# A local attention reordered around values by tokens, with the keys' inverse norms applied on GpSimd

**Trace summary.** One profiled execution on the slowest core, in us unless ns is written; L12 is line 12 of the kernel. 1 busy time (PEld: TensorE's weight loads), 2 busy tenths in 40 slices (PEclk: granted clock), 3 DMA queues, 4 the chain that ended last, 5 costly groups with the idle time before them and its releaser, 6 DMA issues.

```text
span 9103.4 us, 232053 instructions
## 1 busy us (share of the span) xinstructions
PE 7004.0 (77%) x98208; PEld 4314.5 (47%) x98208; DVE 5273.5 (58%) x6596; ACT 3497.1 (38%) x4729; POOL 2960.1 (33%) x2408
## 2 busy tenths in 40 slices
PE   7868888888886657887888888667766688887876
PEld 2235555555553215555555555455544344444434
DVE  7967777777774447777777777232223254344541
ACT  6845555555553005555555555100001122332221
POOL 0046565665652226665656555000000000000000
PEclk8878888888887768888888888555556777777776
DMA  0011110110100000101111010000000000000001
GB/s 14 1 35 30 31 33 28 33 35 29 35 28 25 0 18 25 35 28 35 33 28 35 26 33 28 5 0 0 0 0 20 31 1 1 1 0 0 0 10 41
DMA packets 46817, 180.46 MB, mean 20 GB/s; under 512 B 9744, under 2 KB 10000, under 8 KB 43536
## 3 DMA queue, kind: packets, MB, share of 16 engines
q1 hardware_dynamic: 45840, 166.30, 5.9%
HBM read 64.56 MB, written 1.05 MB: 7 GB/s over the span
## 4 chain that ended last, share of the span: by engine, by line
PE 40%; DVE 7%; issue 7%; ACT 7%; DMA 1%; POOL 1%; DVEq 0%; ACTq 0%; POOLq 0%; SPq 0%
PE ps L716 4%; PE ps L1359 4%; PE ps L1642 3%; PE ps L750 3%; PE ps L1672 3%; PE ps L629 2%; PE ps L664 2%; ACT b_sq L776 2%; PE ps L1691 1%; PE ps L2027 1%; PE ps L742 1%; PE ps L2057 1%; DVE g_rec L1454 1%; PE ps L1309 1%; ACT b_kt L785 1%
## 5 line engine op out<-in xcount | busy, mean ns | idle before, releaser
L580 POOL TENSOR_TENSOR b_sp<-b_raw,b_tab 128x512 f32<-128x512 f32 x768 | 1421.3, 1882 | 159.7 <-ACT b_raw L774 119.7
L716 PE MATMUL ps<-b_pt,b_v 32*64 32x32 f32 x24576 | 698.9, 247 | 180.1 <-issue 179.7
L716 PE MATMUL ps<-b_pt,b_vp 32*64 32x32 f32 x24576 | 685.2, 254 | 186.3 <-issue 185.2
L888 DVE TENSOR_TENSOR b_a<-b_raw,b_tab 128x1024 f32<-128x1024 f32 x384 | 583.6, 1520 | 370.9 <-ACT b_raw L774 370.6
L716 PEld LDWEIGHTS ps<-b_pt,b_vp 32*64 32x64 f32 x24576 | 628.5, 158 | 345.9 <-issue 344.1
L555 POOL TENSOR_TENSOR b_p<-b_p,b_st 128x512 f32<-128x512 f32 x384 | 418.2, 1110 | 1074.9 <-DVE b_st L949 977.9
L988 POOL COPY g_ws<-g_w 128x384 f32 x16 | 8.1, 509 | 2285.6 <-DVE resid L1473 2284.1
L716 PEld LDWEIGHTS ps<-b_pt,b_v 32*64 32x64 f32 x24576 | 650.8, 165 | 181.4 <-issue 181.0
L1733 ACT ACTIVATE g_pr<-ps 128x512 f32<-128x512 f32 x704 | 366.6, 601 | 838.5 <-PE ps L1672 770.6
L664 PE MATMUL ps<-b_kt,b_qt 64*32 64x64 f32 x24576 | 320.2, 243 | 440.6 <-ACT b_kt L788 366.5
L774 ACT COPY b_raw<-ps 128x1024 f32<-128x1024 f32 x384 | 389.8, 1015 | 638.2 <-PE ps L629 636.5
(11 more groups left out here) (335 smaller groups left out, 14740.8 us busy)
## 6 DMA issues: line engine op xcount, KB each, us to landing
b_vp<-b_v SPq DMA_DIRECT2D x192, 384.0 KB, 3.5
b_vp<-b_v SPq DMA_DIRECT2D x192, 128.0 KB, 3.4
m_w<-in_wexp SPq DMA_DIRECT2D x32, 578.0 KB, 4.5
b_wqkv<-in_watt SPq DMA_DIRECT2D x12, 1536.0 KB, 6.8
b_wf<-in_wffn SPq DMA_DIRECT2D x12, 537.5 KB, 4.3
b_wo<-in_watt SPq DMA_DIRECT2D x12, 512.0 KB, 4.6
b_rot<-in_rot SPq DMA_DIRECT2D x2, 1024.0 KB, 5.1
c_gather<-in_gather SPq DMA_DIRECT2D x1, 2048.0 KB, 10.6
```

Source lines behind the costliest of these rows:

```text
L580: m = nc.gpsimd.tensor_tensor(out[:, :, c, :], raw[:, :, 1 - c, :], sin, ALU.mult)
L716: m = nc.tensor.matmul(k.ps[64 * r:64 * r + 64, BANK * (t.pv + j) + 32 * a8:BANK * (t.pv + j) + 32 * a8 + 32], v[rows, 128 * a8 + 64 * r:1 ...
L888: nc.vector.tensor_tensor(out, src, cos, ALU.mult).then_inc(s.t_cos, 1)
```

**Old kernel.**

- median of three executions: 9113.79 us (9100.87 to 9116.95)
- the profiled execution: 9105.22 us, span 9103.4 us
- mean granted clock of TensorE: 0.765
- TensorE matmuls, busy: 7004.0 us (77%)
- VectorE, busy: 5273.5 us (58%)
- ScalarE, busy: 3497.1 us (38%)
- GpSimd, busy: 2960.1 us (33%)

**Task.**

```python
def attn_layer(x, Wqkv, qs, ksc, Wo):
    q, k, v = split_heads(x @ Wqkv)                 # 16 heads of 64
    q = l2norm(q) * qs
    k = l2norm(k) * ksc
    q = q * cos * scale + rotate_half(q) * sin * scale
    k = k * cos * inv + rotate_half(k) * sin * inv
    out = local_attention(q, k, v)                  # 32 queries see 64 keys: own window and the one before
    return merge_heads(out) @ Wo

def ffn_layer(x, g, bln, W1, b1, W2, b2):
    xn = (x - mu) / jnp.sqrt(var + 1e-05) * g + bln
    a, gate = jnp.split(xn @ W1 + b1, 2, -1)
    return a * jax.nn.gelu(gate, approximate=False) @ W2 + b2

for i in range(6):
    x = attn_layer(shift_tokens(x), ...) + x
    x = ffn_layer(shift_tokens(x), ...) + x
```

**Patch.** In the product with the values, the turned attention becomes the weights (32 by 32) and the values the moving side (64 columns), so the result is by tokens. VectorE scales it by the inverse row sums while it evicts it, eight TensorE transposes turn it, ScalarE evicts that, and the output projection moves to the start of the next slot. GpSimd no longer scales the attention. The keys' product with their inverse norms moves from VectorE to GpSimd, between the sines and the subtraction. Square roots and reciprocals of norms become Ln and Exp (-0.5) on ScalarE, here and in all layer norms and in the recurrence's norm, with tables loaded; scores and norms are scaled by a power of two to suit. The shifted token copies of GpSimd become DMAs. The order of the work in a slot is new on every engine, and bank pairs are taken in rotation, each when its fourth user before has been read. The diff, cut to its core:

```diff
+LN_EXP, EXP_TANH, GELU = "natural_log_exp_and_others", "exp_and_others", "gelu_and_others"
+
+
+def table(k, name):
+
+    k.nc.scalar.preload_act_table_set(name)
...
-            nc.scalar.activation(k.ln.sd[c], bank(k, 2 * c + 1), ACT.Sqrt, bias=k.eps).then_inc(s.ln_sd, 1)
+            nc.scalar.activation(k.ln.sd[c], bank(k, 2 * c + 1), ACT.Ln, bias=k.eps).then_inc(s.ln_own, 1)
+            act.wait_ge(s.ln_own, a.n * 4 + b * NCH + (c + 1))
+            nc.scalar.activation(k.ln.sd[c], k.ln.sd[c], ACT.Exp, scale=-0.5).then_inc(s.ln_sd, 1)
...
-            nc.vector.reciprocal(k.ln.sd[c], k.ln.sd[c]).then_inc(s.ln_own, 1)
-            dve.wait_ge(s.ln_own, it + 1)
...
+PAIR_USERS = ("q", "wo", "k", "v", "tq", "tk", "pv", "s", "f", "ot")
...
-                  q=e, k=e + 2, v=4 - e, tq=6 - e, tk=e, f=e + 2, pv=4 - e, s=e, wo=e + 2, f2=e + 3)
+                  **{name: (e + 2 * n) % 8 for n, name in enumerate(PAIR_USERS)}, f2=e + 3)
...
+def take_pair(pe, k, t, name):
+
+    at = PAIR_USERS.index(name)
+    for back in (4, 8, 12, 16):
+        n = at - back
+        user = t if n >= 0 else before_slot(t)
+        if user.i >= FIRST_SLOT and uses(user, PAIR_USERS[n % len(PAIR_USERS)]):
+            bank_read(pe, k, user, PAIR_USERS[n % len(PAIR_USERS)])
+            return
...
+    xs = k.b.xs[w.at % 2]
+    sp.dma_start(xs[0:64, :], k.b.y[0:64, w.cols]).then_inc(s.t_xs, 16)
+    sp.dma_start(xs[64:128, :], k.b.y[64:128, w.cols.start - 1:w.cols.stop - 1]).then_inc(s.t_xs, 16)
...
-    if t.z is not None:
-        need(pool, k, s.t_rec, t.z.n * 3 + 3)
-        for h, pr in enumerate(halves(k.b.p)):
-            nc.gpsimd.tensor_tensor(pr, pr, wide(k.b.st[:, 32 + 8 * h:40 + 8 * h], 64), ALU.mult).then_inc(s.t_sc, 1)
...
-    if t.w is not None:
-        stage_tile(pool, k, t.w)
+    if t.x is not None:
+        need(pool, k, s.t_copy, t.x.n * 7 + 7)
+        need(pool, k, s.t_rot, t.x.n * 3 + 2)
+        keys = k.b.a[t.x.at % 2][:, INNER:2 * INNER].rearrange("p (h d) -> p h d", d=LD)
+        nc.gpsimd.tensor_tensor(keys, keys, wide(k.b.inv[:, 16:32], LD), ALU.mult).then_inc(s.t_sin, 1)
...
+    def project(name, part):
+        take_pair(pe, k, t, name)
+        xs = k.b.xs[x.at % 2]
+        for n in range(2):
+            m = nc.tensor.matmul(bank(k, at[name] + n), xs[:, :], k.b.wqkv[:, INNER * part + 512 * n:INNER * part + 512 * n + 512],
+                                 start=True, stop=True)
+        m.then_inc(s.t_proj, 1)
...
+        project("q", 0)
...
+    if t.done is not None:
+        if t.done.first:
+            need(pe, k, s.w_o, (t.done.layer + 1) * 16)
+        need(pe, k, s.t_o, t.n)
+        for a8 in range(PAIRS):
+            m = nc.tensor.matmul(bank(k, t.wo, cols=128), k.b.wo[:, 128 * a8:128 * a8 + 128],
+                                 k.b.o[:, 128 * a8:128 * a8 + 128], start=(a8 == 0), stop=(a8 == PAIRS - 1))
+        m.then_inc(s.t_out, 1)
...
+    if x is not None:
+        project("k", 1)
+        project("v", 2)
...
+        for i, to in enumerate((t.tq, t.tk)):
+            take_pair(pe, k, t, ("tq", "tk")[i])
+            if i == 0:
+                need(pe, k, s.t_rot, y.n * 3 + 3)
+            else:
+                need(pe, k, s.t_sin, y.n * 3 + 3)
+            for a8 in range(PAIRS):
+                m = nc.tensor.transpose(k.ps[:, BANK * to + 128 * a8:BANK * to + 128 * a8 + 128],
+                                        qk[:, INNER * i + 128 * a8:INNER * i + 128 * a8 + 128], k.m.ident)
+            m.then_inc(s.t_turn, 1)
+    if z is not None:
+        take_pair(pe, k, t, "pv")
+        need(pe, k, s.t_pt, (z.n + 1) * 2)
+        need(pe, k, *previous_values(k, z))
+        for head in range(2 * PAIRS):
+            a8, r = head // 2, head % 2
+            pt = k.b.pt[:, 512 * (a8 // 4):512 * (a8 // 4) + 512].rearrange("p (r a c q) -> p r a c q", r=2, a=4, c=2)
+            for c in range(2):
+                v = k.b.vp[z.at % 2] if c == 0 else k.b.v[z.at % 4]
+                for j in range(4):
+                    rows = slice(32 * j, 32 * j + 32)
+                    m = nc.tensor.matmul(k.ps[rows, BANK * t.pv + 64 * head:BANK * t.pv + 64 * head + 64],
+                                         pt[rows, r, a8 % 4, c, :], v[rows, 64 * head:64 * head + 64],
+                                         start=(c == 0), stop=(c == 1))
+        m.then_inc(s.t_pv, 1)
...
+        take_pair(pe, k, t, "s")
         kt = k.b.kt[y.at % 2]
         need(pe, k, s.t_heads, y.n * 5 + 3)
...
+        take_pair(pe, k, t, "ot")
+        need(pe, k, s.t_scaled, z.n * 2 + 2)
         for a8 in range(PAIRS):
-            pt = k.b.pt[:, 512 * (a8 // 4):512 * (a8 // 4) + 512].rearrange("p (r a c q) -> p r a c q", r=2, a=4, c=2)
-            for r in range(2):
-                for c in range(2):
-                    v = k.b.vp[z.at % 2] if c == 0 else k.b.v[z.at % 4]
-                    for j in range(4):
-                        rows = slice(32 * j, 32 * j + 32)
-                        m = nc.tensor.matmul(
-                            k.ps[64 * r:64 * r + 64, BANK * (t.pv + j) + 32 * a8:BANK * (t.pv + j) + 32 * a8 + 32],
-                            v[rows, 128 * a8 + 64 * r:128 * a8 + 64 * r + 64], pt[rows, r, a8 % 4, c, :],
-                            start=(c == 0), stop=(c == 1))
-        m.then_inc(s.t_pv, 1)
-    if g is not None:
-        if t.kind == "A":
-            need(pe, k, s.f_act, g.n * 6 + 2)
-            if t.i == 8 and not t.last:
-                need(pe, k, s.sc_bc, t.layer + 2)
-        elif t.kind == "B":
-            need(pe, k, s.f_diag, g.n * 2 + 2)
-            nc.tensor.matmul(bank(k, t.f2), k.m.ones, k.f.x[:, :], start=True, stop=True).then_inc(s.f_norm, 1)
-        elif t.kind == "C":
-            need(pe, k, s.f_act, g.n * 6 + 5)
-            o, n = FCH[2]
-            nc.tensor.matmul(k.ps[0:n, BANK * t.f2:BANK * t.f2 + BANK], f.up[:, FF + o:FF + o + n],
-                             k.f.xn[:, :], start=True, stop=True).then_inc(s.f_up, 1)
-        else:
-            need(pe, k, s.f_h, g.n * 4 + 3)
-            o, n = FCH[2]
-            nc.tensor.matmul(k.ps[0:n, BANK * t.f2:BANK * t.f2 + BANK], f.up[:, o:o + n],
-                             k.f.xn[:, :], start=True, stop=True).then_inc(s.f_up, 1)
-    if t.kind == "A" and t.before is not None:
-        need(pe, k, s.f_h, t.before.n * 4 + 4)
-        for c, (o, n) in enumerate(FCH):
-            m = nc.tensor.matmul(bank(k, t.f2), f.down[0:n, C * c:C * c + C], k.f.h[c][0:n, :],
-                                 start=(c == 0), stop=(c == 2))
-        m.then_inc(s.f_down, 1)
-    if z is not None:
-        if z.first:
-            need(pe, k, s.w_o, (z.layer + 1) * 16)
-        need(pe, k, s.t_o, z.n + 1)
-        for a8 in range(PAIRS):
-            m = nc.tensor.matmul(bank(k, t.wo, cols=128), k.b.wo[:, 128 * a8:128 * a8 + 128],
-                                 k.b.o[:, 128 * a8:128 * a8 + 128], start=(a8 == 0), stop=(a8 == PAIRS - 1))
-        m.then_inc(s.t_wo, 1)
+            m = nc.tensor.transpose(k.ps[:, BANK * t.ot + 128 * a8:BANK * t.ot + 128 * a8 + 128],
+                                    k.b.ot[:, 128 * a8:128 * a8 + 128], k.m.ident)
+        m.then_inc(s.t_out, 1)
...
-        nc.scalar.activation(k.b.sd[:, :], k.b.ss[:, :], ACT.Sqrt).then_inc(s.t_copy, 1)
+        need(act, k, s.t_cos, x.n * 5 + 5)
+        need(act, k, s.t_rot, x.n * 3)
+        need(act, k, s.t_sin, x.n * 3)
+        nc.scalar.activation(k.b.sd[:, :], k.b.ss[:, :], ACT.Ln, scale=SQUARE_SCALE).then_inc(s.t_copy, 1)
+        need(act, k, s.t_copy, x.n * 7 + 6)
+        nc.scalar.activation(k.b.inv[:, :], k.b.sd[:, :], ACT.Exp, scale=-0.5).then_inc(s.t_copy, 1)
...
-        need(act, k, s.t_pv, z.n + 1)
-        need(act, k, s.t_wo, z.n)
-        nc.scalar.copy(k.b.o[:, :].rearrange("p (a j q) -> p j a q", a=PAIRS, j=4),
-                       bank(k, t.pv, 4).rearrange("p (j n) -> p j n", j=4)[:, :, 0:256].rearrange("p j (a q) -> p j a q", q=32)
-                       ).then_inc(s.t_o, 1)
-    if g is not None and t.kind == "C":
-        gelu(act, k, t, 2, t.f2)
+        need(act, k, s.t_out, z.n * 2 + 1)
+        nc.scalar.copy(k.b.o[:, :], bank(k, t.ot, 2)).then_inc(s.t_o, 1)
...
+    if g is not None and t.kind == "C":
+        table(k, GELU)
+        for c in range(2):
+            gelu(act, k, t, c, t.f + c)
...
+        for h, pr in enumerate(halves(k.b.p)):
+            need(dve, k, s.t_heads, z.n * 5 + (h + 4))
+            if h == 0:
+                need(dve, k, s.t_rec, z.n * 3)
+            nc.vector.tensor_reduce(k.b.st[:, 16 + 8 * h:24 + 8 * h], pr, AX.X, ALU.add).then_inc(s.t_rec, 1)
+        need(dve, k, s.t_pv, z.n)
         for h in range(2):
             half = slice(512 * h, 512 * h + 512)
-            need(dve, k, s.t_sc, z.n * 2 + h + 1)
             nc.vector.transpose(k.b.pt[:, half], k.b.p[:, half]).then_inc(s.t_pt, 1)
+        need(dve, k, s.t_rec, z.n * 3 + 2)
+        need(dve, k, s.t_scaled, z.n * 2)
```

(177 more changed lines are left out.)

167 lines of the change are left out of this document (60 added, 107 removed).

**Forecast.** TensorE, with waits, bounds the stacks: 20.6 us work plus 1.4 idle make 22.0 us a slot, 1.9 less, times 192 is 365 us; with 97 for norms 462 us, rounded up by 30: 8620 us, range 8400 to 8860.

**Outcome.** New time over old: 1.0038, so close to no change.

The kernel after takes 9144.68 us, median of 11 executions (9123.71 to 9167.85); the kernel before took 9113.67 us in as many (9100.87 to 9118.14). The ratio is 1.0038, with a 95% interval of 1.0027 to 1.0048: slower by 0.4%, clear of noise. The forecast was 8620 us.

The account below looks back on a forecast made before the run.

Parts of the forecast that it names:

- The new order covers the 1.9 us wait for the evicted keys.: TensorE's slot in the stacks: the value product, placed between turned keys and scores, covers the 1.9 us wait before the scores.
- 1.4 us of idle are left in a slot.: TensorE in the stacks: of its 4.3 us idle a slot, 1.4 stay, giving a slot of 22.0 us.
- The value product, 3.6 us, no change.: TensorE's value product: 64 moving columns instead of 32, same matmul count, 3.6 us against 3.7 now, so no change.
- TensorE does 1.0 us more a slot, the eight transposes.: TensorE in the stacks: eight added transposes cost 1.04 us a slot, bringing its work to about 20.6 us.
- The norms, 97 us for 36 reciprocals and 30 for the table loads.: Outside the stacks: 36 reciprocals of about 3.3 us become short Exps, 2.7 us net each, 97 us; table loads 30 us.
- The case for slower that the prediction named: Stacks: value product takes twice 3.7 us, GpSimd's keys' product delays the subtraction; slot 25 us, kernel 9230; chance of slower 0.07.

**Why the prediction was wrong.**

The forecast was 8620 us, 494 below the kernel before, and the result is 31 above. The step that failed is the idle time of TensorE in the two stacks of local attention: 1.4 us a slot (one tile's turn through the program, 192 in both stacks) were forecast and 5.15 were measured.

**The main cause, instructions and not work.** TensorE streams its instructions in blocks of 16 KB (736 packets, 12.06 MB). In each slot the value product (512 records of matmuls and weight loads, too small to last) and the scores (256) now stand back to back, and they eat instructions faster than these arrive. Consecutive fetches start about 3.4 to 3.8 us apart, and each of the 151 longer pauses inspected inside the two blocks ended 0.9 to 1.8 us after a fetch landed. A pause is such idle time, with no semaphore to wait for. In both stacks the pauses rose by 321 us, from 448 to 769, where the semaphore waits fell by 230 and the matmuls' own time rose by 79: 170 us more in all. When half the value product's instructions were taken out (the odd heads left out, each other matmul moving twice the columns), the kernel took 8459.85 us, the instruction packets fell by 192, one a tile, and the pauses to 244 us. With half the columns and all the instructions the block took 6.1 us a slot, hardly less than the 6.4 it took whole. Without their waits the value product and the scores together took 10.1 us a slot for 768 records, 10.2 with half the columns, and 6.7 for 512 records: 3.4 us for 256 records each time.

The Trainium skill, "Runtime: NRT & Kernel Launch", section "Instruction fetch mechanics", says that an engine's instructions are refilled in blocks of 16 KiB, 256 instructions, and that the cost of crossing a block is mostly hidden. The first half agrees with this case: 256 records a slot less were one packet a slot less. The second does not: here 769 us are not hidden, and the measurement decides.

**The new order covers the 1.9 us wait for the evicted keys.** It did: that wait, ahead of the scores, went from 1.91 to 0.05 us a slot. But the pause inside the scores rose from 0.39 to 1.91 us. Where the scores once ran behind a wait, with the feed-forward between them and the value product, the fetches had time. With feed-forward matmuls put between the two blocks again, the pause in the scores fell to 0.86 us a slot, though the kernel took 9243.84 us, as the output projection then waited 1.56 us a slot for its bank pair. It is not true that the old wait was free: with a semaphore wait of 1.48 us a slot put back ahead of the scores, the pause in them fell by only 0.75 us a slot and the kernel took 9375.06 us. By that measure the covered wait explains about 1.0 us (0.75 / 1.48 x 1.9, an estimate) of the 1.5 us by which the pause grew; I put the rest down to the value product that now stands directly ahead, which fits the run that parted the two, but its share alone wasn't measured.

**1.4 us of idle are left in a slot.** There were 5.15 us ((769 + 221) / 192), 4.0 of them pauses, against 4.68 before ((448 + 451) / 192), 2.3 of them pauses. This is the term that was mis-sized, by 3.8 us a slot. The rows had shown it. From 1000 to 2600 us of the kernel before, 67 slots, idle time put down to "issue" came to 102.5 us in the value product, 1.5 us a slot, and 41.6 us in the scores, 0.6 a slot. The prediction read 1.0 us of the former, from one of the product's two rows, as standing ahead of the block, as something an order could remove, and named the latter nowhere. None of it stood ahead: all 89 pauses over 0.3 us lay inside a block. A wait for a semaphore has a releaser; what is called "issue" inside a run of small matmuls has none that another order of the same instructions is sure to remove.

**The value product, 3.6 us, no change.** Its run, the time in which one of its matmul records was open, went from 3.78 to 4.33 us a slot, at a clock that was higher (0.93 against 0.83 in the stretch). With its pauses, of which the forecast gave none to the block, it took 6.38 us, against 5.65 before.

**TensorE does 1.0 us more a slot, the eight transposes.** These took 1.21 us, and all runs together grew by only 0.4 us. The output projection and the feed-forward ran shorter, 2.53 to 1.84 and 4.64 to 3.34 us a slot, while the granted clock over their own records, from 1000 to 2600 us, rose from 0.78 to 0.98 and from 0.64 to 0.87. A wait that was not in the sum, 0.73 us a slot ahead of the transposes of queries and keys (0.01 before), came on top; most of it was for VectorE to have read the bank pair that the output projection and the feed-forward's last matmul wrote.

**The norms, 97 us for 36 reciprocals and 30 for the table loads.** All outside the stacks became 129 us faster, about 113 of them, by estimate, from the layer norms' 16 pairs of blocks at 7.1 us each. The mechanism held and the sum came out close; what the table loads gave was not measured apart. This hides most of the stacks' 170 us.

**The case for slower that the prediction named** had the keys' product on GpSimd delay the subtraction and the value product double its 3.7 us, for 9230 us. The kernel did get slower, but by neither: the value product's run grew to 4.33 us, and with the keys' product back on VectorE the kernel took 9227.84 us, 83 us more.

What stays open: what sets the 3.4 us from one fetch to the next, when a fetch itself lasts 1.08 us; why the clock fell with half the columns (0.80) and with the added wait (0.87); and how much of the new pauses is due to fetches that themselves take a little longer (median 1.08 us against 0.99 before, in a kernel whose other DMAs moved 84240 packets where it was 45840).

**What to carry to other kernels.**

Count the instructions of every block of small matmuls, not only its columns: here, with a 16 KB fetch per 256 of them and some 3.4 us between fetches, a burst of hundreds of them ran at the pace of the fetches, and half the columns in one block made it hardly shorter. Look inside the block for idle time released by "issue"; fewer and wider matmuls took most of it away (pauses from 769 to 244 us, in a kernel that left out half the heads), and a covered wait ahead of the block may come back in good part as a pause within it. Long matmuls between two bursts give the fetches time, if nothing behind them then waits.

**What the runs showed of the hardware that was not expected.**

- A pause in a dense run of small matmuls ends 1.23 to 1.58 us after the end of a 16 KB instruction fetch, nine times in ten, and in all 151 cases between 0.9 and 1.8 us.
- The value product and the scores, back to back, took 3.4 us for every 256 records of theirs, with 768 records a slot, with half of one block's columns, and with 512 records.
- Half the moved columns (32 for 64) in 128 small matmuls (256 records) of 32 rows saved 1.4 us of run a slot and 0.3 us of the block.
- The granted clock in the stack was 0.83 in the kernel before, 0.93 in the one after, with nearly the same busy share (1720.69 against 1674.02 us in 2100), and 0.87 where a wait was added and 0.80 where columns were left out: fewer columns or more idle time did not bring a higher clock. With half the columns it was lowest over the scores, right behind the shortened block: 0.53, against 0.94.
